# Self-attention of a perceiver block in 32-row tiles: rotation of both chunks at once, values on four row groups, sums by TensorE

**Profile.** The page is one execution under the profiler, slowest core; times in us unless marked ns, Lnnn a source line. Parts: engine busy times, 40 slices in busy tenths (PEclk is TensorE's granted clock), DMA queues, the critical chain, the costliest instruction groups (busy, mean ns, idle before and its releaser), DMA issues.

```text
span 86.0 us, 1948 instructions; the slowest of 8 cores (83.7 to 86.0 us)
## 1 busy us (share of the span) xinstructions
PE 72.4 (84%) x784; PEld 46.9 (54%) x784; DVE 43.0 (50%) x150; ACT 31.3 (36%) x83; POOL 12.5 (15%) x23
## 2 busy tenths in 40 slices
PE   4970993999999999997559929997799999999960
PEld 1310971699687897876319503663474225557630
DVE  1224265614936838917676999757674013004040
ACT  0506244490892754802010594621208225202000
POOL 6020747300330000000002440001100000000000
PEclk9999755558999999999999999999999999999997
DMA  0988999999999998000099989999999999920001
GB/s 13 197 174 266 308 349 333 316 305 347 320 354 370 328 313 324 11 0 0 8 290 282 267 248 328 313 328 320 324 324 324 366 347 351 412 80 0 0 0 61
DMA packets 4050, 20.63 MB, mean 240 GB/s; under 512 B 453, under 2 KB 969, under 8 KB 1866
## 3 DMA queue, kind: packets, MB, share of 16 engines
q1 hardware_dynamic: 3610, 19.91, 72.2%
q10 hardware_dynamic: 432, 0.60, 2.4%
HBM read 20.38 MB, written 0.13 MB: 239 GB/s over the span
## 4 chain that ended last, share of the span: by engine, by line
PE 69%; DVE 17%; DMA 7%; issue 2%; ACT 1%; SPq 0%; DVEq 0%
PE kvb L346 12%; DMA wk<-in_wk 7%; PE scores L346 6%; PE tb L409 4%; PE scores L611 4%; PE scores L592 4%; PE kvb L611 4%; PE scores L398 4%; PE scores L341 3%; PE obk L592 2%; PE kvb L592 2%; PE obk L425 2%; PE tb L346 2%; DVE rs L954 2%; DVE roped L958 2%
## 5 line engine op out<-in xcount | busy, mean ns | idle before, releaser
L660 ACT ACTIVATE probs<-scored,nmax 128x257 f32<-128x257 f32 x16 | 8.0, 501 | 3.7 <-DVE nmax L846 3.7
L846 DVE CUSTOM_DVE_ANT_0 scored<-scores,mask_all 128x257 f32<-128x257 f32 x16 | 5.8, 421 | 1.4 <-PE scores L398 1.4
L341 PE MATMUL obk<-zeros 128*128 128x512 bf16 x14 | 5.3, 539 | 1.2 <-DVE zeros L825 1.2
L853 DVE COPY pT<-tb 128x512 f32<-128x512 f32 x4 | 2.8, 692 | 6.1 <-PE tb L409 6.1
L667 ACT ACTIVATE pT<-tb 128x512 f32<-128x512 f32 x4 | 2.4, 597 | 8.8 <-PE tb L409 8.8
L409 PE MATMUL tb<-cst,probs 128*128 128x128 f32 x32 | 5.2, 294 | 0.0
L781 POOL TENSOR_TENSOR var<-mv,eps 128x1 f32<-128x1 f32 x3 | 0.6, 189 | 31.9 <-DVE mv L815 31.9
L776 POOL TENSOR_TENSOR ctxL<-ctxT,ctxH 128x516 fp32r<-128x516 f32 x3 | 3.8, 1279 | 8.6 <-ACT ctxH L647 8.6
L341 PE MATMUL scores<-zeros 128*128 128x512 bf16 x16 | 4.1, 380 | 0.5 <-DVE total L819 0.5
L398 PE MATMUL scores<-kT,qblk 32*64 32x258 f32 x64 | 3.2, 465 | 1.4 <-DVE mask_all L878 1.4
L346 PE MATMUL kvb<-ctxH,wkH 128*128 128x258 f32 x8 | 2.3, 375 | 2.3 <-DVE wkL L834 2.3
(11 more groups left out here) (212 smaller groups left out, 156.8 us busy)
## 6 DMA issues: line engine op xcount, KB each, us to landing
w<-in_w SPq DMA_DIRECT2D x16, 1024.0 KB, 20.4
late<-in_late SPq DMA_DIRECT2D x1, 1288.0 KB, 11.4
ctxT<-in_ctx SPq DMA_DIRECT2D x3, 258.0 KB, 8.8
ctxT<-in_ctx ACTq DMA_DIRECT2D x1, 258.0 KB, 6.1
wk<-in_wk SPq DMA_DIRECT2D x1, 256.0 KB, 5.9
wq<-in_wq SPq DMA_DIRECT2D x1, 256.0 KB, 7.7
wv<-in_wv ACTq DMA_DIRECT2D x1, 256.0 KB, 7.9
cst<-in_consts SPq DMA_DIRECT2D x1, 225.0 KB, 8.7
```

Of the source, the lines that this page charges most:

```text
L341: mm(bank[:], zeros[:, 0:P], zeros[:], start=True, stop=True)
L660: A(probs[:, h, r % 2, 0:KEYS], scored[:, i % RING], ACT.Exp, bias=nmax[:, i:i + 1], scale=-1.0, accum_out=rsum[:, b, r:r + 1]).then_inc(a ...
L846: dve.tensor_tensor_reduce(scored[:, i % RING], sbk[r][:, 0:KEYS], mask_all[:, b, 0:KEYS], -1.0, 3e38, ALU.add, ALU.min, accum_out=nmax[:, ...
L853: dve.tensor_copy(pT[:, 0].rearrange("p g k n -> p (g k n)"), tb[0][:]).then_inc(dve_t.sem, 1)
```

**Old kernel.**

| | before |
|---|---|
| median of 3 runs | 88.57 us (88.52 to 89.87) |
| the profiled execution, its own time | 87.75 us |
| its span, slowest core (core 6) | 86.0 us (cores 83.7 to 86.0) |
| PE busy | 72.4 us, 84% |
| DVE busy | 43.0 us, 50% |
| ACT busy | 31.3 us, 36% |
| POOL busy | 12.5 us, 15% |
| share of the chain that ended last: PE, DVE | 69%, 17% |
| granted TensorE clock, cores | 0.934 to 0.980 |

**Computes.**

```python
def _L0_attn_ref(x, Wq, Wk, Wv, Wo, bo):       # x is the layer norm; H = 16, HD = 16, SCALE = 1 / HD
    q = (x @ Wq.T).reshape(b, n, H, HD).transpose(0, 2, 1, 3)
    k = (x @ Wk.T).reshape(b, n, H, HD).transpose(0, 2, 1, 3)
    v = (x @ Wv.T).reshape(b, n, H, HD).transpose(0, 2, 1, 3)
    q, k = _rope(q), _rope(k)                  # _rope(t) = t * cos + rot * sin, rot = pairs (-t2, t1)
    add_mask = jnp.where(i[:, None] >= i[None, :], 0.0, NEG)
    scores = jnp.einsum('bhqd,bhkd->bhqk', q, k) * SCALE + add_mask
    attn = jax.nn.softmax(scores, axis=-1)
    out = jnp.einsum('bhqk,bhkd->bhqd', attn, v)
    return out.transpose(0, 2, 1, 3).reshape(b, n, H * HD) @ Wo.T + bo

x = x + cross_attention(_layernorm(x), ctx, mask)    # 257 keys a batch
x = x + _L0_attn_ref(_layernorm(x), ...)             # 32 keys a batch, causal
x = x + experts(_layernorm(x))                       # 8 experts, top 8 rows each, gelu
```

**Modification.** Keys and queries are each one bank of 256 columns, and the swap, the products with cos and sin and the sum work on both chunks at once; queries come first. The query, not the key, is spread into the two heads of a 32-row pair (qblk2, by ACT alone), and a tile product of 32x64 gives the scores of one head pair, batch and chunk into one of four banks (one per group of 32 rows), with rows being chunk, head and query. Maxima, subtractions, exponentials and transposes go by two of these banks at a time. The values are made once per chunk and head of a pair on each of four 32-row groups (32 products of 64 columns), and DVE writes them apart (vp2), multiplied by the deviations of their rows, which a small product with rep4 spreads. Row sums come from a product of the turned probabilities with expand, into the same banks as the attended heads; DVE inverts 128x128 of them per chunk and multiplies. Six warm products become three, into another bank. POOL has no work in the stage any more but the last deviation, and a memset of 128x1024 at the start goes. The constants grow by 90 columns.

Below are the core of it and the removed lines whose replacement isn't plain from the kernel above; the removed blocks of the TensorE, ScalarE and VectorE programs stand there in full.

```diff
-    a["headmask"] = 0.25 * (p[:, None] // DK == np.arange(8)[None])
-    a["rep"] = q[:, None] == s[None]
+    a["rowpair"] = p[:, None] // S % 2 == np.arange(2)[None]
+    a["rep4"] = q[:, None] == q[None]
-    a["causal"] = np.where((p[:, None] < S) & (p[:, None] < s[None]), NEG, 0.0)
+    a["causal"] = np.where(q[:, None] < s[None], NEG, 0.0)
...
-        sc, ex, pT2 = (laid(n, k * H * S, [C, 8, S]) for k, n in enumerate(("sc", "ex", "pT2")))
-        ri_rep = laid("ri_rep", 3 * H * S, [C, 8, DK])
-        first2 = laid("first2", 4 * H * S, [C, B, S])
+        sc, ex, pT2 = (laid(n, k * H * S, [NQ, B, S]) for k, n in enumerate(("sc", "ex", "pT2")))
+        vp2 = laid("vp2", 3 * H * S, [B, NQ, 2, DK])
+        inverse = laid("inverse", 4 * H * S, [C, P])
...
-        kblk = laid("kblk", 0, [C, B, 8 * S])
+        qblk2 = laid("qblk2", 0, [C, B, 2, S])
...
-        rope_bank = {"k0": sbk[0], "k1": sbk[1], "q0": sbk[2], "q1": kv[0]}
+        rope_bank = {"q": kvb, "k": obk}
         other_bank, xin_bank = kv, (sbk[:2], tb)
-        v2_bank, score, attended = tb[1], (kv[1], obk), sbk[:2]
+        v2_bank, deviation_bank, attended = tb[1], tb[0], (kvb, obk)
...
+            for n, w in (("q", wqs), ("k", wks)):
+                for c in range(C):
+                    m = product(rope_bank[n][:, c * P:(c + 1) * P], [(w[:, j, c * P:(c + 1) * P], xT2[:, j]) for j in range(C)])
+                m.then_inc(pe_p.sem, 1)
+            pe.wait_ge(*pool_i("ones"))
+            pe.wait_ge(*dve_n[1]("diagonal"))
+            mm(deviation_bank[:, 0:P], ones[:], diagonal[:], start=True, stop=True)
+            pe.wait_ge(*dve_d("own"))
+            mm(deviation_bank[:, P:P + B], k_("rep4"), own_rstd[:], start=True, stop=True).then_inc(pe_p.sem, 1)
+
+            for b in range(B):
+                for j in range(C):
+                    for g in range(2 * C):
+                        c, h = divmod(g, 2)
+                        dims = wvs[:, j, c * P:(c + 1) * P].rearrange("p (r h d) -> p r h d", h=2, d=DK)[:, :, h]
+                        m = mm(v2_bank[S * g:S * (g + 1), b * NQ * DK:(b + 1) * NQ * DK], xT2[:, j, b * S:(b + 1) * S], dims,
+                               start=(j == 0), stop=(j == C - 1))
+            m.then_inc(pe_p.sem, 1)
+
+            for r in range(NQ):
+                for c in range(C):
+                    rows = slice(2 * S * c, 2 * S * (c + 1))
+                    own = slice(Q * r, Q * (r + 1))
+                    mm(sbk[r][rows, 0:P], k_("rep4")[own, rows], over(k_("causal")[own], B, 1), start=True, stop=False)
+
+            pe.wait_ge(*act_p("q1"))
+            pe.wait_ge(*dve_p("sumk"))
+            for half in range(2):
                 for b in range(B):
+                    for r in (2 * half, 2 * half + 1):
+                        rows = slice(Q * r, Q * (r + 1))
+                        for c in range(C):
+                            m = mm(sbk[r][2 * S * c:2 * S * (c + 1), b * S:(b + 1) * S],
+                                   qblk2[rows, c, b].rearrange("p h q -> p (h q)"), roped[rows, 0, c, b * S:(b + 1) * S],
+                                   start=False, stop=(b == B - 1))
                 m.then_inc(pe_ss.sem, 1)
+            pe.wait_ge(*dve_d("pair"))
             mm(proj2_bank[:, 0:D], ones[0:1], bo[:, 1], start=True, stop=False)
+            warm(kvb, 3)
+
+            pe.wait_ge(*dve_p("v1"))
+            for half in range(2):
+                pe.wait_ge(*dve_s(f"pT{half}"))
+                for r in (2 * half, 2 * half + 1):
+                    for b in range(B):
+                        for c in range(C):
+                            rows = slice(2 * S * c, 2 * S * (c + 1))
+                            mm(attended[c][Q * r:Q * (r + 1), b * S:(b + 1) * S], vp2[rows, b, r].rearrange("p h d -> p (h d)"), pT2[rows, r, b],
+                               start=True, stop=True)
+                    for c in range(C):
+                        rows = slice(2 * S * c, 2 * S * (c + 1))
+                        m = mm(attended[c][Q * r:Q * (r + 1), P:2 * P], k_("expand")[rows, c * Q:(c + 1) * Q],
+                               pT2[rows, r].rearrange("p b q -> p (b q)"), start=True, stop=True)
+            m.then_inc(pe_ss.sem, 1)
             for j in range(C):
                 pe.wait_ge(*dve_s(f"att{j}"))
                 m = mm(proj2_bank[:, 0:D], att2[:, j].rearrange("p b q -> p (b q)"), wo2[:, j], start=False, stop=(j == C - 1))
...
+            act.wait_ge(*dve_p("sumq"))
+            for h in range(2):
+                A(qblk2[:, :, :, h], roped[:, 1].rearrange("p c (b q) -> p c b q", b=B), ACT.Copy, scale=k_("pairhead")[:, h:h + 1]
+                  ).then_inc(act_p.sem, 1)
+            for half in range(2):
+                r = slice(2 * half, 2 * half + 2)
+                act.wait_ge(*dve_s(f"sub{half}"))
+                A(ex[:, r], sc[:, r], ACT.Exp).then_inc(act_s.sem, 1)
...
-            pool.memset(vz[:], 0.0).then_inc(pool_i.sem, 1)
...
-            pool.wait_ge(d_cst, 16)
-            pool.tensor_copy(causal8[:].rearrange("p (h k) -> p h k", h=8), over(k_("causal"), 8, 1)).then_inc(pool_w.sem, 1)
             deviation(1)
-            for c in range(C):
-                pool.wait_ge(*dve_p(f"sumk{c}"))
-                TT(kblk[:, c].rearrange("p b (h k) -> p b h k", h=8)[:, :, 4:8],
-                   over(roped[:, 0, c].rearrange("p (b k) -> p b k", b=B), 4, 2),
-                   over(over(k_("headmask")[:, 4:8], S, 2), B, 1), ALU.mult).then_inc(pool_b.sem, 1)
             deviation(2)
...
+            TS(own_rstd[:], k_("batch_minus").rearrange("p (b k) -> p b k", b=B)[:, :, 0], rstd[:, 1:2], -1.0, ALU.mult, ALU.mult
+               ).then_inc(dve_d.sem, 1)
+            swap_pairs = [p ^ 1 for p in range(Q)]
+            for n in "qk":
+                dve.wait_ge(*pe_p(n))
+                dve.stream_shuffle(swapped[:, "kq".index(n)].rearrange("p c n -> p (c n)"), rope_bank[n][:, 0:D], swap_pairs
+                                   ).then_inc(dve_p.sem, 1)
+            dve.wait_ge(*pe_p("deviations"))
+            tables = cst[:, OFF["cos"][0]:OFF["sin"][1]].rearrange("p (t s) -> p t s", t=2)
+            TT(angles[:], over(deviation_bank[:, 0:P].rearrange("p (b s) -> p b s", b=B), 2, 1), over(tables, B, 2), ALU.mult
+               ).then_inc(dve_d.sem, 1)
+            TT(pair_rstd[:], over(deviation_bank[:, P:P + B], 2, 2), over(k_("rowpair"), B, 1), ALU.mult).then_inc(dve_d.sem, 1)
+            dve.wait_ge(*dve_d("angles"))
+            by_cos, by_sin = (over(angles[:, t].rearrange("p b s -> p (b s)"), C, 1) for t in range(2))
+            for n in "qk":
+                side = "kq".index(n)
+                TT(rc[:, side], rope_bank[n][:, 0:D].rearrange("p (c n) -> p c n", c=C), by_cos, ALU.mult).then_inc(dve_p.sem, 1)
+                dve.wait_ge(*dve_p(f"swap{n}"))
+                TT(rs[:, side], swapped[:, side], by_sin, ALU.mult).then_inc(dve_p.sem, 1)
+                dve.wait_ge(*dve_p(f"sin{n}"))
+                TT(roped[:, side], rc[:, side], rs[:, side], ALU.add).then_inc(dve_p.sem, 1)
+            dve.wait_ge(*pe_p("v"))
+            dve.wait_ge(*dve_d("pair"))
+            for h in range(2):
+                TT(vp2[:, :, :, h], v2_bank[:, 0:D].rearrange("p (b r d) -> p b r d", b=B, r=NQ),
+                   over(over(pair_rstd[:, :, h], NQ, 2), DK, 3), ALU.mult).then_inc(dve_p.sem, 1)
+            for half in range(2):
+                r, flat = slice(2 * half, 2 * half + 2), slice(2 * half * B, 2 * (half + 1) * B)
+                m = scores_all[:, r, 0:P].rearrange("p r (b k) -> p r b k", b=B)
+                dve.wait_ge(*pe_ss(f"s{half}"))
+                RED(mx2[:, flat].rearrange("p (r b) -> p r b", r=2), m, X, ALU.max).then_inc(dve_s.sem, 1)
+                dve.wait_ge(*dve_s(f"max{half}"))
+                TT(sc[:, r], m, over(mx2[:, flat].rearrange("p (r b) -> p r b", r=2), S, 3), ALU.subtract).then_inc(dve_s.sem, 1)
+            for half in range(2):
+                r = slice(2 * half, 2 * half + 2)
+                dve.wait_ge(*act_s(f"exp{half}"))
+                dve.transpose(pT2[:, r].rearrange("p r b q -> p (r b q)"), ex[:, r].rearrange("p r b k -> p (r b k)")
+                              ).then_inc(dve_s.sem, 1)
+            dve.wait_ge(*pe_ss("attended"))
             for c in range(C):
+                dve.reciprocal(inverse[:, c], attended[c][:, P:2 * P]).then_inc(dve_s.sem, 1)
+                dve.wait_ge(*dve_s(f"inverse{c}"))
+                TT(att2[:, c].rearrange("p b q -> p (b q)"), attended[c][:, 0:P], inverse[:, c], ALU.mult).then_inc(dve_s.sem, 1)
             dve.wait_ge(*pe_ss("projected"))
             summed(x2[:], proj2_bank[:, 0:D], x1[:], 2).then_inc(dve_s.sem, 1)
```

(83 more changed lines are left out.)

**Effect.** The edit cost 4.8% of the run time.

The kernel after the change took 93.31 us (median of 4, 92.53 to 93.88) where the kernel before took 88.56: a ratio of 1.048, 95% interval 1.036 to 1.060. It is slower by 4.75 us.

A forecast was written before the change was run, and what follows sets the result against it. A serial self-attention chain led by DVE, then a TensorE-bound feed-forward: the chain would end at 56.4 instead of 58.04 us, saving 1.6 us, less 0.2 us for 32-column tile products, giving 87.2 us, range 86.1 to 88.5.

The forecast's parts named there:

- what the chain saves passes to the end: Self-attention's serial chain between x1 and x2: its 1.6 us saving should reach the end, the feed-forward behind being bound by TensorE.
- The rotation would take 4.1 us behind the diagonal: Self-attention's start: two swaps, angles, six rotation steps at 0.42 us and two small ones, from 46.14 to 50.2 us.
- From there 3.4 us more to the second transpose: After the rotation: two value products on DVE, 0.8 us, then six steps of 0.42, 2.6 us, to 53.6 us.
- Each 128x128 reciprocal would take 0.35 to 0.45 us: DVE behind values and sums: two wide reciprocals at that price; with two products 1.3 us for the four, to 55.75.
- The second half of the values and sums, 20 tile products, would end 0.85 us behind the second transpose: TensorE after the second transpose: 20 tile products per half, about 0.85 us, ending at 54.45 us.
- It would end slower, at about 90.5 us: Reciprocals over 1 us each eat 1.3 us; half clock for 2 us of feed-forward costs 2 us; slower had chance 0.08.

**Why the prediction was wrong.**

Forecast was 87.2 us, a gain of 1.4, with 0.08 for slower by over 2%; measured was 93.31, a loss of 4.75 (ratio 1.048, 1.036 to 1.060).

**The main cause is TensorE's clock.** The prediction added up the new chain at full clock and took it that what the chain saves passes to the end, since the experts behind it are bound by TensorE. That step failed. In the changed kernel all eight cores fell to half clock (1.2 GHz) in or just behind self-attention, four of them for 17 us, well into the experts. From the sum of x2, the stage's output, to the end nothing was changed, yet seven cores took 28.17 to 30.27 us there; core 3, which had its clock back by then, took 27.81, just what the kernel before takes. On six cores that is about 2.26 us. From the sum of x1, its input, to that of x2, cores 0, 1 and 7 took 17.15 us without the stall (described below); with wide products of zeros put in TensorE's two waits of the stage (1.5 us for the rotation, 1.4 us for the first reciprocal), the five cores that kept their clock took 14.91 us for the same work, also without the stall. That is another 2.24 us. Together they make 4.5 of the 4.84 us by which the two stretches grew; what is left is the stall, and 0.18 us by which the new stage is longer than the old one (14.73 us) even at full clock.

With those wide products of zeros the whole kernel took 91.02 us, 2.3 less. It didn't win back all: three cores still fell, for 6.8 us; four of the other five fell once more at 78 us, in the experts; and at full clock the stall is no longer hidden.

What TensorE had done before the fall: on core 0 it had been idle 1.5 us for the rotation and was at score products of 32 columns. The kernel before idles there as well, for 1.7 us, and never fell; its work on both sides of the wait is wider products. This first wait matters: the five cores fell 7.4 to 7.6 us after the sum of x1, and with the wait filled, by wide products of zeros (together with the second wait) or by 24 thin ones (32x64 tiles), no fall behind it came before 10.2 us. The thin value product ahead of the wait is not needed for the fall: with it back in one piece all eight cores still fell and the kernel took 93.76 us. The stall isn't needed either, as no core of that run had it. The three cores that fell late, at 56.2 to 56.8 us, did so within the second wait, for the first reciprocal. The change also took out three of six wide products of zeros between scores and values. They stood behind the place where five cores fell; whether they would have kept the other three, no run shows. With both waits filled, core 4 still fell at 51.6 us, after this (48.0 to 51.6 us; columns: us, then busy time and instructions of PE, weight loads, DVE, ACT and POOL, then the granted clock, DMA share, GB/s), most of it score products and a product of one row:

```profile
48.00:51.60 3.60, 2.78 (x95) 1.77 (x98) 3.20 (x9) 1.03 (x3) 0.00 (x0) 1.00 1.02 296
51.60:53.00 1.40, 0.80 (x20) 0.35 (x14) 0.25 (x1) 0.00 (x0) 0.00 (x0) 0.50 1.01 275
```

No run separates what the waits cost from what the narrow score products cost; that stays open. The Trainium skill ("TensorE: Matmul & The Clock Gate", section "What's actually happening") says that the gate is set by how busy PE has been recently; the traces agree as far as filling the waits kept the clock on five of eight cores.

**Step by step.** *The rotation would take 4.1 us behind the diagonal:* it took 4.3 (45.62 to 49.92 on core 1). Right within 0.2. *From there 3.4 us more to the second transpose:* 3.47 on core 2, at full clock. Right.

*Each 128x128 reciprocal would take 0.35 to 0.45 us, where the row of a 128x8 one had 181 ns:* this failed, and it is the term of the sum that was most mis-sized. A 128x128 reciprocal took 0.95 us, where a copy of that size took 0.28. From the two sizes an estimate is 6.4 ns a column and 0.13 us beside, so the narrow one is mostly cost that doesn't grow with the columns. With copies in place of the two and the waits filled, the kernel took 89.75 us against 91.02, and the stage, at full clock and without its stall, 13.70 us against 14.91. The kernel before takes 14.73. So the reciprocals, at 1.2 us more than copies, used up more than the 1.03 us that the stage would have saved. The Trainium skill ("VectorE: DVE Perf Modes", section "First, the fixed hardware budget") says that the reciprocal is an iterative divide with a repeat count of 8. No run here shows the count; that it takes 3.4 times as long as a copy agrees in kind.

*The second half of the values and sums, 20 tile products, would end 0.85 us behind the second transpose:* at full clock, with the stall taken off, it was 0.97 on core 2, so the price was nearly right (its own 40 weight loads to the end took 0.94). What the sum left out is the stall: 0.3 to 1.9 us on seven cores, behind the 27th of the 80 weight loads of both halves, so inside the first half. In every kernel that had it, whatever its products were, PE ran dry after exactly 592 weight loads and went on 2.2 to 3.2 us after the start of a 16 KB instruction fetch; that fetch starts 2.8 to 5.7 us after load 464, while the weights' DMA fills the engines (share 1.00). Whether PE waits goes with how long the 128 loads from 464 to 592 last. In the kernel before they last 12.7 us, and in the changed kernel with the value product in one piece (60 loads fewer, so that the 592nd comes behind the stage) 8.7 to 9.9 us: no core waited. In the changed kernel the tile products run through them in 5.7 to 6.9 us. With 56 narrow products in place of 7 wide ones at the start of the kernel (49 loads more) they last 3.9 to 4.1 us, and every core waited 2.1 to 3.0 us; that kernel took 94.33 us. Why the fetch starts late isn't shown. Around load 336, at 38 to 41 us with the DMA idle, the fetch of the next block began 1.0 to 1.2 us after it on seven cores of the changed kernel, but 2.0 us after it on the eighth, and no run took the weights' DMA away. On the cores at half clock the stall is short, 0.0 to 0.6 us, so it is a small part of the measured loss and the next cost in line. The Trainium skill ("Runtime: NRT & Kernel Launch", section "Instruction fetch mechanics") says that instructions come in blocks of 16 KiB, each 256 instructions, and that crossing a block is mostly hidden. 128 weight loads with their 128 products agree with the 256. Here the crossing isn't hidden, and the measurement decides.

*It would end slower, at about 90.5 us, if the wide reciprocals cost over 1 us each and the experts ran at half clock for 2 us of their work, which costs 2 us more:* this branch had the right mechanism, and 0.08 was far too low for it. The reciprocals came close to it (0.95 us each). The half clock was mis-sized: 2 us of loss were allowed for, where the clock cost 4.5, with four cores at half clock for 17 us. The branch also had the clock fall only together with slow reciprocals, but five of the eight cores fell at 49.6 to 51.5 us, before any reciprocal had run.

**What to carry to other kernels.**

A change that makes an engine's products shorter can cost more than it saves: look at what the stage leaves TensorE to do on both sides of its waits, and price a fall of its clock not at the length of the wait but at what the traces show, here up to 17 us at half clock. Count instructions beside columns: four for each small float32 product here (two weight loads, two products). Then compare the time that 128 weight loads last with the fetch of the next block: while the weights' DMA was running, 8.7 us or more was enough here, 6.8 to 6.9 us left a wait of 0.0 to 0.6 us, and 3.0 to 5.8 us one of 0.9 us or more. Never scale a reciprocal from a narrow row.

**What the runs showed of the hardware.**

Where the clock is half, PE reads as busy and the loss shows in code that nobody touched: 27.81 us of unchanged work became 30.07. Filling two waits of 1.5 and 1.4 us with wide products of zeros was worth 2.3 us, and with them the instruction stall was 0.9 to 2.2 us on every core, where it had been 0.0 to 0.6 us on the cores at half clock. PE ran dry after exactly 592 weight loads in every kernel that stalled, on work as different as tile products, score products and wide products of zeros. The 16 KB instruction fetch that it waited for began 2.8 to 5.7 us after load 464 with the weights under way, and PE went on 2.2 to 3.2 us after its start. A 128x128 reciprocal on DVE took 945 to 959 ns, a copy 278 to 292.
